# A graph attention layer with layer norm on eight cores: the work ahead of the main loop in another order

## The chip, the cores and the metric

The kernel runs on 8 cores of one Trainium2 chip. Each core has the engines that the profile calls PE (matrix products; PEld is its weight load), DVE (vector engine), ACT (scalar engine), POOL (GpSimd) and SP, which here only issues DMAs. Every engine takes its own instructions in order, and semaphores order them across engines. The metric is the device time in microseconds (us) of the slowest of the eight cores; a verdict rests on the median of several runs.

## The reference, cut to what matters

```python
def _L0_gnn_ref(x, adj, W, b_W, a_vec, b_a):      # x: 8192 x 128, adj: 8192 x 8192 of 0 and 1
    h = x @ W.T + b_W
    a1, a2 = a_vec[:128], a_vec[128:]
    e = (h @ a1)[:, None] + (h @ a2)[None, :] + b_a[0]
    e = jnp.where(e > 0, e, 0.2 * e)
    attention = jax.nn.softmax(jnp.where(adj > 0, e, -9e15), axis=1)
    return attention @ h

def reference(x, adj, W, b_W, a_vec, b_a):
    return layernorm(x + _L0_gnn_ref(x, adj, W, b_W, a_vec, b_a), axis=-1)
```

A score is the sum of a row's and a column's number, and only its sign decides between the two slopes. So the exponential of a score falls into a factor of the row and a factor of the column, and attention becomes products of 0-or-1 masks with scaled rows of x.

## The kernel before, in words

Each core has 1024 rows of the result ("own" rows, 8 blocks of 128) and all 8192 columns as 64 tiles of 128, which go through the kernel in 32 pairs. adj comes transposed as 32-bit integers, 1 MB for a pair, into a ring of 8 (`adj_ring`); x comes in groups. SP issues all loads in one queue: parameters, the first two x loads, pair 0 in two halves (L274, `first_in`), then the pairs one by one (L281). From pair 8 on SP waits until a ring buffer was read (`edge_done`, `act_edge_done`).

For each pair: ACT writes two `sign` arrays of 1024 (own row's score against the column's, L358); DVE, and in part ACT, turns adj into bytes (`edge`, L732 on DVE, L376 on ACT); DVE joins the two into a positive and a negative mask (L737, L742); and for each tile and block PE multiplies the two masks with the tile's scaled x, in a high and a low half-precision part (`parts`, L535 and L537). The scaled x is a product on DVE (L682), the high part a cast on ACT (L371), the low part a difference on DVE (L717). DVE also makes each tile's column scores (L656). Everything runs in the order in which each engine's block of code writes it; pairs reach the main loop on DVE, ACT and PE through semaphores.

Ahead of that loop is the head, which the change touches:

- POOL sets constants. The first DVE steps (L635) make a row of indices in `index_row`; a small PE product (L508) turns it into a column, and DVE compares the two into the identity `ident` (L644).
- When the parameters are in, DVE repeats the vectors (L637) and PE makes W's products (L493 to L496): `w2_row` for column scores (copied by DVE, L639), `w1_col` for the own scores (copied by ACT, L338), and the constant `e0` (L340, L342 on ACT).
- PE turns the first 8 tiles of x (transposes, L515), ACT copies them (`xt_own`, L396), PE multiplies them with `w1_col` (own scores, L501, and as columns, L526), and ACT copies the scores to `s_row` (L382).
- DVE makes the scores of the first tiles, a shift (`tops`), then after ACT's exponentials (L349, L350) the products of pairs 0 and 1 (`first_product`); ACT casts their high parts (L364, `first_high_parts`), DVE takes the low ones (L708, `first_low_parts`).
- Pair 0 is done in two halves on DVE: `first_signs` (L721), `first_edges` (L726), `positive` (L737), `negative` (L742).
- `keep_busy(n)` (L484 to L487) issues n PE products of zeros, whose results nothing reads. L487 is their line.

After the head, the last 6 tiles of all blocks are multiplied block by block, and each block is normalised and stored.

## Time and profile before

| what | value |
|---|---|
| median of 3 runs (lowest, highest) | 155.18 us (155.02, 155.3) |
| the profiled execution's own time | 155.85 us |
| its span on the slowest core (core 5), and on all cores | 154.1 us; 152.6 to 154.1 us |
| busy share of the span on core 5 | PE 89%, DVE 89%, ACT 84%, POOL 7% |
| DMA | 38.82 MB, mean 252 GB/s over the span |

A span runs from a core's first to its last instruction; the time of an execution holds the slowest span and about 1.75 us around it (155.85 less 154.1). A busy share is a mean over the head, the loop and the tail, which have different limits. In a timeline row the first two numbers are start and duration in us; a bracket at the end is the idle time of the engine ahead of it and what ended that.

### The profile page before, as it was taken

To read this page: it belongs to the slowest core of one execution; us is meant where nothing else is said; L and a number is where in the kernel's file an instruction comes from. 1 tells how busy PE (TensorE), PEld (TensorE's weight loads), DVE (VectorE), ACT (ScalarE), POOL (GpSimd) and SP (SyncE) were. 2 spreads that over 40 slices of the span, in tenths; PEclk is the share of its full clock that TensorE was granted. 3 is DMA by queue.
4 is the path that set the end of the run, shared out by engine and by line. 5 is a ranking of instruction groups with operands and counts; after the bars stand their busy time and mean duration, and the time that the engine had idled before them with its cause. 6 is when DMAs were issued, how large, how long until landed. Compare 5 with 4: busy or idle time off the path is not lost.

```text
span 154.1 us, 4200 instructions; the slowest of 8 cores (152.6 to 154.1 us)
## 1 busy us (share of the span) xinstructions
PE 136.5 (89%) x1621; PEld 122.8 (80%) x1621; DVE 136.8 (89%) x356; ACT 129.8 (84%) x178; POOL 11.2 (7%) x26
## 2 busy tenths in 40 slices
PE   6898896979999599999999999999999998999620
PEld 1696785978888589899999999999999997899410
DVE  4359999999999999999996999999999999777880
ACT  3259998998987999999997999998999999536650
POOL 2000100202020000500400030030000000000000
PEclk9999999999999999999999999999999999999995
DMA  5799999999999999999999999999999400000111
GB/s 90 128 314 347 318 295 348 324 326 311 330 320 338 347 323 314 314 338 345 285 322 349 342 321 330 347 340 334 311 332 346 172 17 0 4 0 17 36 55 47
DMA packets 7512, 38.82 MB, mean 252 GB/s; under 512 B 832, under 2 KB 2112, under 8 KB 3520
## 3 DMA queue, kind: packets, MB, share of 16 engines
q1 hardware_dynamic: 7488, 38.51, 76.8%
q8 instruction: 14, 0.23, 0.7%
q14 instruction: 10, 0.08, 0.2%
HBM read 37.98 MB, written 0.52 MB: 250 GB/s over the span
## 4 chain that ended last, share of the span: by engine, by line
DVE 31%; DMA 18%; PE 8%; issue 7%; ACT 5%; DVEq 1%; ACTq 0%; SPq 0%
DMA adj_ring<-adj_t 18%; DVE edge L732 8%; DVE masks L737 6%; DVE parts L717 5%; DVE prod L682 4%; PE psum L537 3%; DVE masks L742 3%; PE psum L535 3%; ACT sign L358 3%; DVE scrap L656 2%; ACT edge L376 1%; DVE y L882 1%; PE psum L574 1%; DVE stats L887 1%; PE psum L570 0%
## 5 line engine op out<-in xcount | busy, mean ns | idle before, releaser
L535 PE MATMUL psum<-parts,masks 128*128 128x258 f16 x512 | 118.3, 273 | 7.3 <-DVE masks L742 4.2
L537 PE MATMUL psum<-parts,masks 128*128 128x129 f16 x1024 | 118.4, 221 | 0.0
L537 PEld LDWEIGHTS psum<-parts,masks 128*128 128x128 fp8e4 x1024 | 99.8, 97 | 6.7
L358 ACT ACTIVATE sign<-s_row,s_neg 128x1024 int8<-128x1024 f32 x63 | 68.4, 1136 | 0.0
L535 PEld LDWEIGHTS psum<-parts,masks 128*128 128x128 fp8e4 x512 | 50.3, 98 | 10.2 <-DVE masks L742 5.0
L732 DVE TENSOR_SCALAR edge<-adj_ring 128x1024 uint8<-128x1024 int32 (+1 forms) x31 | 27.6, 890 | 1.2 <-DMA adj_ring<-adj_t 1.2
L737 DVE SCALAR_TENSOR_TENSOR masks<-edge,sign 128x512 uint32<-128x512 uint32 (+1 forms) x33 | 22.3, 675 | 1.2 <-ACT edge L376 0.4
L376 ACT ACTIVATE edge<-adj_ring,half 128x1024 int8<-128x1024 int32 x19 | 21.6, 1135 | 0.9 <-DMA adj_ring<-adj_t 0.9
L742 DVE SCALAR_TENSOR_TENSOR masks<-edge,masks 128x512 uint32<-128x512 uint32 (+1 forms) x33 | 22.0, 667 | 0.3
L682 DVE TENSOR_TENSOR prod<-x_all,vk 128x1032 f32<-128x1032 f32 (+1 forms) x17 | 19.7, 1161 | 0.1
L717 DVE TENSOR_TENSOR parts<-prod,parts 128x1032 f16<-128x1032 f32 x15 | 18.4, 1224 | 0.0
L371 ACT CAST parts<-prod 128x1032 f16<-128x1032 f32 x15 | 15.8, 1054 | 1.5 <-DVE prod L682 1.5
L656 DVE SCALAR_TENSOR_TENSOR scrap<-x_all,w_row 128x128 f32<-128x128 f32 x60 | 14.3, 284 | 0.0
L328 POOL TENSOR_SCALAR vk<-v,tops 128x16 f32<-128x16 f32 (+1 forms) x8 | 5.7, 708 | 84.4 <-ACT v L350 84.4
L433 ACT ACTIVATE scaled<-psum,u 128x258 f32<-128x258 f32 x8 | 3.8, 476 | 6.2 <-PE psum L537 6.2
L391 ACT ACTIVATE scaled<-x_all 128x1032 f16<-128x1032 f32 x8 | 8.4, 1053 | 0.0
L487 PE MATMUL psum<-busy 128*128 128x512 f16 x15 | 5.9, 516 | 1.4 <-POOL busy L314 1.4
L574 PE MATMUL psum<-wt,num_t 128*128 128x128 f32 x16 | 3.7, 310 | 2.1 <-ACT num_t L439 2.1
L326 POOL COPY x_all<-tops 128x8 f32<-128x8 f32 (+1 forms) x8 | 4.8, 604 | 7.9 <-DVE tops L669 7.9
L861 DVE SCALAR_TENSOR_TENSOR high<-psum,u,scaled 128x129 f32<-128x129 f32 x8 | 2.8, 353 | 2.7 <-ACT scaled L433 2.7
L656 DVE DVE_READ_ACCUMULATOR scrap<-x_all,w_row 128x1 f32 x60 | 4.8, 80 | 0.0
L574 PEld LDWEIGHTS psum<-wt,num_t 128*128 128x128 f32 x16 | 2.4, 190 | 2.7 <-ACT num_t L439 2.7
(95 smaller groups left out, 72.8 us busy)
## 6 DMA issues: line engine op xcount, KB each, us to landing
adj_ring<-adj_t SPq DMA_DIRECT2D x31, 1024.0 KB, 25.9
x_all<-x_groups SPq DMA_DIRECT2D x7, 516.0 KB, 26.9
adj_ring<-adj_t SPq DMA_DIRECT2D x2, 512.0 KB, 8.9
x_all<-x_groups SPq DMA_DIRECT2D x2, 258.0 KB, 4.8
out<-o SPq DMA_DIRECT2D x8, 64.0 KB, 1.6
par<-params SPq DMA_DIRECT2D x1, 128.0 KB, 24.7
par<-params SPq DMA_DIRECT2D x1, 66.0 KB, 2.9
```

Source lines behind the costliest of these rows:

```text
L358: nc.scalar.activation(sign[:, p % SIGN_RING, k * R:(k + 1) * R], s1_row[:], ACT.Sign, bias=s2_neg[:, t:t + 1], scale=-1.0).then_inc(sign_ ...
L371: nc.scalar.copy(quad_parts(q, 0), prod[:, q % PROD_RING, :, :, :]).then_inc(hi_done, 1)
L376: nc.scalar.activation(edge8[:, p % SIGN_RING, R:PAIR * R], adj_ring[:, p % ADJ_RING, R:PAIR * R], ACT.Sign, bias=half[:], scale=-1.0).the ...
L391: nc.scalar.activation(square[:], x_all[:, g * GROUP:(g + 1) * GROUP, :].rearrange("p t d -> p (t d)"), ACT.Square, accum_out=x_sq[:, g:g ...
L535: nc.tensor.matmul(acc_pos(b), mask(0), part(0, 0, PARTS), start=(t == 0), stop=(t == TILES - 1), skip_group_check=True)
L537: last = nc.tensor.matmul(acc_neg(b), mask(1), part(1, lo, lo + DA), start=False, stop=(t == TILES - 1 and lo > 0), skip_group_check=True)
L656: nc.vector.scalar_tensor_tensor(scrap[:, t % SCRAPS, :], x_all[:, t, 0:D], -1.0, w2_row[:], ALU.mult, ALU.mult, accum_out=s2_neg[:, t:t + ...
L682: return nc.vector.tensor_tensor(out, x_all[:, lo:hi, :].rearrange("p t (a d) -> p t a d", a=1).to_broadcast([P, hi - lo, 2, DA]), vk[:, : ...
L717: nc.vector.tensor_tensor(quad_parts(q, DA), prod[:, q % PROD_RING, :, :, :], quad_parts(q, 0), ALU.subtract).then_inc(lo_done, 1)
L732: nc.vector.tensor_scalar(edge[:, p % SIGN_RING, cols], adj_ring[:, p % ADJ_RING, cols], 0.0, float(EDGE), ALU.is_gt, ALU.mult).then_inc(e ...
L737: return nc.vector.scalar_tensor_tensor(masks[:, p % MASK_RING, 0, words], edge32[:, p % SIGN_RING, words], EDGE * WORD, sign32[:, p % SIG ...
L742: return nc.vector.scalar_tensor_tensor(masks[:, p % MASK_RING, 1, words], edge32[:, p % SIGN_RING, words], EDGE * WORD, masks[:, p % MASK ...
```

## The change

The head is written in another order, on four engines; the loop and the tail are the same, and so is SP's queue. What each instruction computes stays, apart from 9 of the 15 `keep_busy` products, which are gone; W's products land in other PSUM banks (7 and 5 for 0 and 1).

- POOL zeroes `index_row` first, where it was last of six.
- PE: the index product stands ahead of W's products, and the one for `e0` behind the transposes. Fillers stand 2, 2, 2 where they stood 5, 1, 2, 1, 6.
- DVE: `ident` comes ahead of the copy of `w2_row`. Both edges and low parts of pair 0 come ahead of its signs, and the own row and column scores (`row_scores`, `own_column_scores`) behind its first negative mask.
- ACT: the exponentials stand between the two copies of turned tiles, `e0` behind these, and both casts ahead of both copies of own scores.
- PE's first tile waits, at its block 6, for the own column scores as well.

```diff
         def _(pool):
+            nc.gpsimd.memset(index_row[:], 0.0).then_inc(index_step, 1)
+            nc.gpsimd.memset(busy[:], 0.0).then_inc(busy_set, 1)
             nc.gpsimd.memset(ones[:], 1.0).then_inc(consts, 1)
-            nc.gpsimd.memset(busy[:], 0.0).then_inc(busy_set, 1)
...
-            nc.gpsimd.memset(index_row[:], 0.0).then_inc(index_step, 1)
...
-            for n in range(2):
+            def turned_tiles(n):
                 act.wait_ge(xt_ps, n + 1)
                 nc.scalar.copy(xt_own[:, n * 512:(n + 1) * 512], psum[:, n, :]).then_inc(xt_sb, 1)
+
+            turned_tiles(0)
             column_factors(0)
+            turned_tiles(1)
+            act.wait_ge(w_ps, 4)
+            nc.scalar.activation(e0[:, 0:1], psum[:, 5, 0:1], ACT.Identity, bias=par[:, COLS + 3:COLS + 4]).then_inc(e0_step, 1)
...
+            first_high_parts(0)
+            first_high_parts(1)
             own_scores_out(0)
-            first_high_parts(0)
             own_scores_out(1)
-            first_high_parts(1)
...
             pe.wait_ge(busy_set, 1)
-            keep_busy(5)
...
+            keep_busy(2)
             pe.wait_ge(consts, 4)
             pe.wait_ge(index_step, 8)
             nc.tensor.matmul(psum[:, 6, 16:17], index_row[:], mean_of[:, 0:1], start=True, stop=True).then_inc(index_ps, 1)
             keep_busy(2)
...
             last.then_inc(s1_col_ps, 1)
-            keep_busy(6)
+            keep_busy(2)
...
                     if t == 0 and b == 6:
                         pe.wait_ge(s1_col_step, 1)
+                        pe.wait_ge(s2_done, GROUP)
...
             first_product(1)
+            first_edges(0)
             first_low_parts(0)
+            first_edges(1)
+            first_low_parts(1)
             dve.wait_ge(s1_sb, 2)
             first_signs(0)
             for k in range(PAIR):
-                first_edges(k)
...
                 if k == 0:
-                    row_scores()
-                    own_column_scores()
                     dve.wait_ge(first_pos, 1)
...
                 if k == 0:
-                    first_low_parts(1)
+                    row_scores()
+                    own_column_scores()
```

DVE's program from the products of pairs 0 and 1 to the main loop, before (`parts` are the low parts, `edge` at L726 the halves of pair 0, L732 pair 1):

```order
L682 TENSOR_TENSOR prod<-x_all,vk 128x516 x2
L708 TENSOR_TENSOR parts<-prod,parts 128x4x129
L721 TENSOR_SCALAR sign<-s_row,s_neg 128x1024
L726 TENSOR_SCALAR edge<-adj_ring 128x1024
L737 SCALAR_TENSOR_TENSOR masks<-edge,sign 128x256
L755 TENSOR_SCALAR s_col<-psum,e,tops 128x8
L761 TENSOR_SCALAR s_neg<-psum 128x4
L742 SCALAR_TENSOR_TENSOR masks<-edge,masks 128x256
L708 TENSOR_TENSOR parts<-prod,parts 128x4x129
L726 TENSOR_SCALAR edge<-adj_ring 128x1024
L737 SCALAR_TENSOR_TENSOR masks<-edge,sign 128x256
L742 SCALAR_TENSOR_TENSOR masks<-edge,masks 128x256
```

The same stretch of DVE's program now (its lines have moved by two or three):

```order
L684 TENSOR_TENSOR prod<-x_all,vk 128x516 x2
L728 TENSOR_SCALAR edge<-adj_ring 128x1024
L710 TENSOR_TENSOR parts<-prod,parts 128x4x129
L728 TENSOR_SCALAR edge<-adj_ring 128x1024
L710 TENSOR_TENSOR parts<-prod,parts 128x4x129
L723 TENSOR_SCALAR sign<-s_row,s_neg 128x1024
L739 SCALAR_TENSOR_TENSOR masks<-edge,sign 128x256
L744 SCALAR_TENSOR_TENSOR masks<-edge,masks 128x256
L757 TENSOR_SCALAR s_col<-psum,e,tops 128x8
L763 TENSOR_SCALAR s_neg<-psum 128x4
L739 SCALAR_TENSOR_TENSOR masks<-edge,sign 128x256
L744 SCALAR_TENSOR_TENSOR masks<-edge,masks 128x256
```

Two edges and a low part stood behind the sign, and stand ahead of it now; nothing was added or dropped.

PE's program from W's products to the column form of the own scores, before (`busy` is a filler, `ident,x_all` a transpose):

```order
L493 MATMUL psum<-par,repeated 128x128
L494 MATMUL psum<-repeated,par 128x128
L495 MATMUL psum<-par 128x1
L496 MATMUL psum<-par,repeated 128x2
L487 MATMUL psum<-busy 128x512
L508 MATMUL psum<-mean_of,index_row 128x1
L487 MATMUL psum<-busy 128x512 x2
L515 MATMUL psum<-ident,x_all 128x128 x4
L519 MATMUL psum<-top_part,mean_of 128x2
L515 MATMUL psum<-ident,x_all 128x128 x4
L487 MATMUL psum<-busy 128x512
L501 MATMUL psum<-xt_own,w_col 128x256 x4
```

PE's program now, from the index product to the same own scores (L494 in its numbering):

```order
L507 MATMUL psum<-mean_of,index_row 128x1
L489 MATMUL psum<-busy 128x512 x2
L511 MATMUL psum<-par,repeated 128x128
L512 MATMUL psum<-repeated,par 128x128
L513 MATMUL psum<-par 128x1
L500 MATMUL psum<-ident,x_all 128x128 x4
L518 MATMUL psum<-top_part,mean_of 128x2
L500 MATMUL psum<-ident,x_all 128x128 x4
L521 MATMUL psum<-par,repeated 128x2
L494 MATMUL psum<-xt_own,w_col 128x256 x4
```

The transposes follow W's products directly; the index product and its two fillers are ahead of these.

## Rows read from the trace of the kernel before

**Rows 1.** Spans and granted clock of three cores.

```profile
core 0: 153.4 us, clock 0.976
...
core 4: 153.2 us, clock 0.981
core 5: 154.1 us, clock 0.987
```

**Rows 2.** Stretches of core 5: length, busy us (instructions), granted clock, DMA share, GB/s.

```profile
18.00:63.00 45.00, 39.76 (x503) 35.95 (x501) 43.91 (x118) 42.07 (x51) 4.78 (x10) 1.00 0.99 324
...
3.00:84.00 81.00, 73.72 (x852) 65.74 (x851) 73.80 (x198) 71.42 (x88) 7.48 (x13) 1.00 0.98 315
84.00:120.00 36.00, 36.00 (x472) 33.74 (x470) 35.71 (x61) 35.16 (x41) 2.62 (x3) 1.00 0.99 332
```

**Rows 3.** Timeline of DVE, edges of pair 18, on cores 5, 4 and 0.

```profile
84.29 0.69 DVE L732 TENSOR_SCALAR edge<-adj_ring 128x1024 uint8<-128x1024 int32 x1 [1.16 <-DMA adj_ring<-adj_t]
...
83.36 0.69 DVE L732 TENSOR_SCALAR edge<-adj_ring 128x1024 uint8<-128x1024 int32 x1 [0.43 <-DMA adj_ring<-adj_t]
...
82.79 0.68 DVE L732 TENSOR_SCALAR edge<-adj_ring 128x1024 uint8<-128x1024 int32 x1
```

**Rows 4.** Core 0: timeline row of pair 18's DMA issue; its us to landing.

```profile
56.64 0.33 SPq L281 DMA_DIRECT2D adj_ring<-adj_t  x1
...
adj_ring<-adj_t SPq DMA_DIRECT2D x1, 1024.0 KB, 25.3
```

**Rows 5.** Cores 0 and 3: timeline, first edges of pair 1, last tile product.

```profile
17.75 0.69 DVE L732 TENSOR_SCALAR edge<-adj_ring 128x1024 uint8<-128x1024 int32 x1
...
141.91 0.28 PE L537 MATMUL psum<-parts,masks 128*128 128x129 f16 x2
...
16.38 0.69 DVE L732 TENSOR_SCALAR edge<-adj_ring 128x1024 uint8<-128x1024 int32 x1
...
141.98 0.28 PE L537 MATMUL psum<-parts,masks 128*128 128x129 f16 x2
```

**Rows 6.** Waits of core 3: waiter, releaser, us in total, times, longest.

```profile
ACT edge L376 <- DMA adj_ring<-adj_t: 2.6, 4, 1.1
...
DVE edge L732 <- DMA adj_ring<-adj_t: 0.9, 3, 0.4
```

**Rows 7.** Timeline of DVE in the head, core 5.

```profile
5.18 0.29 DVE L639 COPY w_row<-psum 128x128 f32<-128x128 f32 x1 [0.95 <-PE psum L493]
...
7.19 0.29 DVE L644 TENSOR_SCALAR ident<-index_row,index_col 128x128 f32<-128x128 f32 x1
...
12.79 0.70 DVE L708 TENSOR_TENSOR parts<-prod,parts 128x516 f16<-128x516 f32 x1 [0.16 <-ACT parts L364]
13.40 0.75 DVE L721 TENSOR_SCALAR sign<-s_row,s_neg 128x1024 int8<-128x1024 f32 x1
14.07 0.69 DVE L726 TENSOR_SCALAR edge<-adj_ring 128x1024 uint8<-128x1024 int32 x1
...
18.01 0.69 DVE L732 TENSOR_SCALAR edge<-adj_ring 128x1024 uint8<-128x1024 int32 x1
```

**Rows 8.** Timeline of ACT in the head, core 5: second copy of own scores.

```profile
12.59 0.68 ACT L382 ACTIVATE s_row<-psum,e 128x512 f32<-128x512 f32 x1
```

**Rows 9.** Timeline of PE in the head, core 5.

```profile
1.35 2.31 PE L487 MATMUL psum<-busy 128*128 128x512 f16 x5 [1.35 <-POOL busy L314]
...
10.05 1.89 PE L501 MATMUL psum<-xt_own,w_col 128*128 128x256 f32 x8
11.78 1.84 PE L526 MATMUL psum<-w_col,xt_own 128*128 128x2 f32 x16
13.49 1.46 PE L487 MATMUL psum<-busy 128*128 128x512 f16 x6
```

**Rows 10.** Core 5: timeline of SP's issue of pair 0; DMA issues, both halves.

```profile
2.12 0.90 SPq L274 DMA_DIRECT2D adj_ring<-adj_t  x2
...
adj_ring<-adj_t SPq DMA_DIRECT2D x2, 512.0 KB, 8.9
```

More of the change, by code:

```diff
@@ L337, in _ @@
             act.wait_ge(w_ps, 3)
-            nc.scalar.copy(w1_col[:], psum[:, 1, 0:P + 1]).then_inc(w1_sb, 1)
-            act.wait_ge(w_ps, 4)
-            nc.scalar.activation(e0[:, 0:1], psum[:, 5, 0:1], ACT.Identity, bias=par[:, COLS + 3:COLS + 4]).then_inc(e0_step, 1)
-            act.wait_ge(e0_step, 1)
-            nc.scalar.activation(e0[:, 1:2], psum[:, 5, 1:2], ACT.Identity, bias=e0[:, 0:1]).then_inc(e0_step, 1)
+            nc.scalar.copy(w1_col[:], psum[:, 5, 0:P + 1]).then_inc(w1_sb, 1)
             def column_factors(r):
@@ L487, in keep_busy @@
                     nc.tensor.matmul(psum[:, 4, 0:BUSY], busy[:, 0:P], busy[:], start=True, stop=True)
-            pe.wait_ge(busy_set, 1)
-            keep_busy(5)
-            pe.wait_ge(params_in, 16)
-            pe.wait_ge(repeats, 1)
-            nc.tensor.matmul(psum[:, 0, 0:D], repeated[:, 1, :], par_part(W_AT), start=True, stop=True).then_inc(w_ps, 1)
-            nc.tensor.matmul(psum[:, 1, 0:P], par_part(W_AT), repeated[:, 0, :], start=True, stop=True).then_inc(w_ps, 1)
-            nc.tensor.matmul(psum[:, 1, P:P + 1], par_part(W_AT), par_part(COLS + 1, 1), start=True, stop=True).then_inc(w_ps, 1)
-            nc.tensor.matmul(psum[:, 5, 0:2], repeated[:, 2, :], par_part(COLS, 2), start=True, stop=True).then_inc(w_ps, 1)
             def own_scores(n):
@@ L502, in own_scores, with turn_tiles @@
                                  start=True, stop=True).then_inc(s1_ps, 1)
-            keep_busy(1)
-            pe.wait_ge(w1_sb, 1)
+            def turn_tiles(n):
+                pe.wait_ge(x_in[n], 16)
+                for k in range(QUAD):
+                    last = nc.tensor.transpose(psum[:, n, k * P:(k + 1) * P], x_all[:, n * QUAD + k, 0:D], ident[:])
+                last.then_inc(xt_ps, 1)
+            pe.wait_ge(busy_set, 1)
+            keep_busy(2)
             pe.wait_ge(consts, 4)
@@ L509, in _ @@
             keep_busy(2)
+            pe.wait_ge(params_in, 16)
+            pe.wait_ge(repeats, 1)
+            nc.tensor.matmul(psum[:, 7, 0:D], repeated[:, 1, :], par_part(W_AT), start=True, stop=True).then_inc(w_ps, 1)
+            nc.tensor.matmul(psum[:, 5, 0:P], par_part(W_AT), repeated[:, 0, :], start=True, stop=True).then_inc(w_ps, 1)
+            nc.tensor.matmul(psum[:, 5, P:P + 1], par_part(W_AT), par_part(COLS + 1, 1), start=True, stop=True).then_inc(w_ps, 1)
             pe.wait_ge(ident_made, 1)
+            turn_tiles(0)
+            pe.wait_ge(first_top, 2)
             pe.wait_ge(w2_sb, 1)
-            for n in range(2):
-                pe.wait_ge(x_in[n], 16)
-                for k in range(QUAD):
-                    last = nc.tensor.transpose(psum[:, n, k * P:(k + 1) * P], x_all[:, n * QUAD + k, 0:D], ident[:])
-                last.then_inc(xt_ps, 1)
-                if n == 0:
-                    pe.wait_ge(first_top, 2)
-                    nc.tensor.matmul(psum[:, 7, 0:2], mean_of[:], top_part[:], start=True, stop=True).then_inc(tops_ps, 1)
-            keep_busy(1)
+            nc.tensor.matmul(psum[:, 7, 0:2], mean_of[:], top_part[:], start=True, stop=True).then_inc(tops_ps, 1)
+            turn_tiles(1)
+            pe.wait_ge(w1_sb, 1)
+            nc.tensor.matmul(psum[:, 5, 0:2], repeated[:, 2, :], par_part(COLS, 2), start=True, stop=True).then_inc(w_ps, 1)
             for n in range(R // 256):
@@ L637, in _ @@
             nc.vector.tensor_copy(repeated[:], par_part(COLS, 3).rearrange("p (k a) -> p k a", a=1).to_broadcast([P, 3, P])).then_inc(repeats, 1)
-            dve.wait_ge(w_ps, 1)
-            nc.vector.tensor_copy(w2_row[:], psum[:, 0, 0:D]).then_inc(w2_sb, 1)
             dve.wait_ge(index_ps, 1)
@@ L644, in _ @@
             nc.vector.tensor_scalar(ident[:], index_row[:], index_col[:, 0:1], None, ALU.is_equal).then_inc(ident_made, 1)
+            dve.wait_ge(w_ps, 1)
+            nc.vector.tensor_copy(w2_row[:], psum[:, 7, 0:D]).then_inc(w2_sb, 1)
             dve.wait_ge(w2_sb, 1)
```

2 lines of the change are left out of this document (added).

## The prediction

> **What bounds the kernel now.** I read first the spans of the cores, then the stretches of the slowest core, then the timelines of DVE, ACT and PE in the head, and last the waits on DMA. The slowest core is core 5 with 154.1 us, 0.7 behind core 0 and 0.9 behind core 4 [rows 1]. In the stretch from 18 to 63 us DVE is busy 43.9 of 45.0 us and PE only 39.8; from 84 to 120 DVE is busy 35.7 of 36.0 [rows 2]. So once the loop runs, DVE is the engine that has no time left, and an earlier start of its loop would move everything behind it one for one, if nothing else held it. But the DMA queues are at a share of 0.98 from 3 to 84 us and 0.99 from 84 to 120 [rows 2]: the adjacency comes as fast as it is going to come, and DVE follows closely behind. Where it catches up, it waits. On core 5 that is at pair 18: its edges start at 84.29 after 1.16 us of waiting for adj_ring; on core 4 the wait is 0.43; on core 0 there is none [rows 3]. How close core 0 is can be worked out: the load of its pair 18 is issued at 56.64 and lands 25.3 us later, at 81.9, and the edges start at 82.79 [rows 3, 4]. Its margin is 0.85 us. An issue that waits 25 us in its queue also says that releasing a ring buffer earlier makes nothing land earlier; the load would just stand longer in the queue.
>
> Two cores of the same execution show what an earlier loop is worth. Core 3 starts the edges of pair 1 at 16.38, core 0 at 17.75, so core 3 is 1.37 us ahead when the loop begins. Its last tile product starts at 141.98, that of core 0 at 141.91 [rows 5]. The lead is gone, and core 3's waits say where: its ACT waited 2.6 us and its DVE 0.9 us for adjacency [rows 6]. That is the pattern I expect of the change.
>
> **The change part by part.** First what it does to the start of the loop, on core 5.
>
> POOL and PE, identity. Before, `w2_row` was copied at 5.18 to 5.47 us, and the scores of the first tiles had to let the identity go first, which ended at 7.48 [rows 7]. With the index row zeroed first and its product ahead of W's, the identity falls into the time in which PE waits for the parameters, and the scores can start right behind `w2_row`, near 5.5: 1.9 us earlier. The transposes move by about as much, as they waited for the same identity. Behind the identity, at 7.48, is where they would stay if the new order failed, so the gain of this part lies between 0 and 1.9; I take 1.9 since the row of `w2_row` needs nothing of the identity.
>
> ACT, own scores. Their second half was copied at 12.59 to 13.27 [rows 8]. It moves 1.9 us forward with the transposes, and about 0.8 back, for one more cast (0.6) and the two small `e0` steps that now stand ahead of it: 12.2.
>
> DVE, pair 0. The sign started at 13.40 and the loop (edges of pair 1) at 18.01, which is 4.61 us [rows 7]. Two edges at 0.69 and one low part at 0.70 leave that stretch [rows 7]: 4.61 - 0.69 - 0.69 - 0.70 = 2.53. When can the sign start? The edges of pair 0 now stand ahead of it, and the second half of pair 0 is what they wait for. Both halves are issued from 2.12 to 3.02 us and take 8.9 to land [rows 10], so the second is there at 11.5 to 12.0. Taking 12.0, an edge and a low part give 12.0 + 0.69 + 0.70 = 13.4, later than the own scores at 12.2, which are therefore hidden by 1.2 us. The loop starts at 13.4 + 2.5 = 15.9: 2.1 us earlier on core 5. That is the head's gain. The added wait for the half holds up everything behind it on DVE, but only until a moment at which the sign started before anyway. The wait added on PE, for the own column scores at block 6 of the first tile, holds the tile products behind it; the two column steps take under half a us on DVE behind the first negative mask, and six blocks of PE stand ahead, so I count nothing.
>
> PE, fillers. Nine of 15 products go. They cost nobody anything: the last six end at 14.95 [rows 9], when the first edges, which run from 14.07 to 14.76 [rows 7], have just been made and no mask yet. What they may hold up is the clock. The granted clock is 1.00 in all stretches [rows 2], but the first five fillers of 512 columns take 2.31 us together, some 0.43 from start to start, and the last six take 1.46, some 0.21 [rows 9]: the first is the level of 1.2 GHz, the second that of 2.4. Own scores and column products ran at the higher one, in 1.89 and 1.84 us [rows 9], after PE had been at work with few gaps. If both ran at the lower level, they would take 1.89 and 1.84 longer. The own scores would come at 14.1 instead of 12.2 and cost 0.7; the column products would cost up to 1.8 more, but stand behind two mask steps: the head's gain would fall from 2.1 to between 0 and 1.3. The upper bound is that nothing is lost. I take no loss, as the nearer rows are those at the higher level.
>
> The Trainium skill, TensorE: Matmul & The Clock Gate, Part 1: The HAM clock gate, says that the half clock is the default, that sustained work lifts it, and that an idle PE falls back. By this rule the change would pay for fewer fillers with own scores and first tile products at half speed, and the sum of the head would be that lower one. The trace agrees that the first fillers ran at half and the last ones at full speed; no run here shows the head with fewer of them.
>
> So the head gives 2.1 us on core 5, and the loop does not keep it. Core 5 waited 1.16 us at pair 18 and will wait 1.16 + 2.1 there; its end does not move. Core 4 likewise. Core 0 keeps its margin of 0.85 us and no more. In the profiled execution the sum is therefore 155.85 - 0 = 155.85. The median of the runs shown is 155.18, 0.67 less, which is about what core 5 lay behind core 0 (0.7) [rows 1]. So I read the timed runs as executions whose slowest core looks like core 0: 155.18 less the 1.75 around the span is 153.4. Such a core can gain up to 0.85, but then the slowest core is one that waits already, like core 4 at 153.2, which would leave 0.2. Between 0.2 and 0.85 I take 0.4, nearer to the waiting core, since cores 3, 4 and 5 all wait: 155.18 - 0.4 = 154.8.
>
> **The rivals.** One: the adjacency takes everything back, and the time stays at 155.0 to 155.3. Core 3 speaks for it, whose 1.37 us were worth nothing at the last tile product [rows 5]; against it, that a core with a margin, as core 0, must gain something.
>
> Two: in timed runs the loads come earlier than under the profiler, no core waits at pair 18, and most of the head's gain shows: 0.9 to 1.3 us, so 153.9 to 154.3. The 0.67 us between the profiled execution and the median speak for it; the DMA share of 0.98 speaks against much room.
>
> Three, slower: PE enters the loop at 1.2 GHz and stays there. Before, six fillers ran until 14.95 [rows 9]; now two stand there, so PE is idle longer ahead of the first tile product. Tile products at half speed take twice as long. PE has 45.0 - 39.8 = 5.2 us of idle time between 18 and 63 us [rows 2]. Each us of loop at the low level costs 0.5, so below some 10 us at the low level nothing is lost; that is the point from which it decides. At 14 us the cost is 7 - 5.2 = 1.8: 157.0. The own scores at the lower level would eat up the earlier start too. Against it: tile products are dense from the first on, and fillers as dense were at the higher level.
>
> That the change does not do what it says is hardly a rival here: the order is written out by hand.
>
> **How the numbers follow.** A difference of up to 0.2%, 0.31 us, cannot be told from none with this kernel. The forecast, a part of the head's gain kept, has 0.5, with a range of its own of 154.5 to 155.0; three quarters of that lie below 154.87, so 0.37 of faster and 0.13 of no change. Rival one has 0.27, nearly all of it no change, 0.02 of it slower. Rival two has 0.15, all faster. Rival three, with whatever else would make the head worse, has 0.08. Faster is 0.37 + 0.15 = 0.52, same 0.13 + 0.25 = 0.38, slower 0.02 + 0.08 = 0.10. The range from 154.0 to 155.4 takes in rival one and most of rival two, and leaves rival three out.
>
> **What would show it.** Right: the scores of the first tiles start near 5.5 us, DVE waits for the second half of pair 0 and not for own scores, the edges of pair 1 start at 15.5 to 16.2 on most cores, and more cores than before show DVE or ACT waiting for adj_ring, most of all at pair 18, by up to 3 us. Last tile products then lie only a few tenths earlier. Wrong: own scores or column products with starts twice as far apart, a sign that waits for `s_row`, or a PE without its idle time between 18 and 63 us. If edges start 2 us earlier and the last tile products too, the loads had more room than I read from core 0's margin. If loads land earlier with an earlier issue, my reading of the queue was wrong.

## The result, and the profile after

The changed kernel took 153.77 us (median of 7 runs, 153.39 to 154.27) against 155.18 for the kernel before in the same measurement (7 runs, 154.66 to 155.64): a ratio of 0.991, 95% interval 0.9885 to 0.9933. A ratio, here and below, is estimated from the runs of both kernels and can lie up to 0.3% from that of the two medians. That is 1.41 us faster where 0.4 was forecast, and below the range of 154.0 to 155.4. The direction was right, the size was not.

The spans of three cores after the change (us from first to last instruction, mean granted clock), as in [rows 1]:

```profile
core 0: 152.0 us, clock 0.981
...
core 4: 151.2 us, clock 0.964
core 5: 150.9 us, clock 0.968
```

Core 5, the slowest before with 154.1, is now the quickest; core 0 is the slowest. Stretches of core 5 after (length, busy us of PE, PEld, DVE, ACT, POOL, granted clock, DMA share, GB/s), answering [rows 2]:

```profile
3.00:18.00 15.00, 13.83 (x70) 11.76 (x71) 11.45 (x36) 10.51 (x19) 1.09 (x3) 0.90 0.97 289
18.00:63.00 45.00, 41.63 (x527) 37.90 (x526) 44.04 (x121) 42.79 (x51) 5.06 (x9) 0.99 0.99 327
3.00:84.00 81.00, 76.46 (x871) 69.46 (x872) 76.48 (x204) 74.30 (x91) 8.06 (x13) 0.98 0.99 323
84.00:120.00 36.00, 36.00 (x475) 33.96 (x473) 36.00 (x59) 35.65 (x43) 2.21 (x3) 1.00 0.97 328
```

DVE still has no time left from 18 us on (44.0 of 45.0, then all of 36.0). The loads are as dense as before, but moved 323 GB/s from 3 to 84 us where they moved 315. DVE's head on core 5, with the names of [rows 7]:

```profile
3.85 0.28 DVE L644 TENSOR_SCALAR ident<-index_row,index_col 128x128 f32<-128x128 f32 x1
4.88 0.29 DVE L646 COPY w_row<-psum 128x128 f32<-128x128 f32 x1 [0.75 <-PE psum L511]
5.21 0.29 DVE L658 SCALAR_TENSOR_TENSOR scrap<-x_all,w_row 128x128 f32<-128x128 f32 x1
...
10.62 0.69 DVE L728 TENSOR_SCALAR edge<-adj_ring 128x1024 uint8<-128x1024 int32 x1 [1.27 <-DMA adj_ring<-adj_t]
...
13.05 0.75 DVE L723 TENSOR_SCALAR sign<-s_row,s_neg 128x1024 int8<-128x1024 f32 x1
...
15.70 0.69 DVE L734 TENSOR_SCALAR edge<-adj_ring 128x1024 uint8<-128x1024 int32 x1
16.77 0.69 DVE L739 SCALAR_TENSOR_TENSOR masks<-edge,sign 128x512 uint32<-128x512 uint32 x1 [0.37 <-ACT edge L371]
```

The identity is done at 4.13 us, before PE has made W's first product, for which DVE then waits 0.75 us; the scores follow `w_row` at once, and the loop (edges of pair 1) starts at 15.70, where it started at 18.01. The mean over the cores went from 17.67 to 15.47 us. New is the last row: the first mask of pair 1 waits for ACT. PE and ACT on the same core, answering [rows 8, 9]:

```profile
7.79 3.76 PE L494 MATMUL psum<-xt_own,w_col 128*128 128x256 f32 x8
11.34 2.01 PE L527 MATMUL psum<-w_col,xt_own 128*128 128x2 f32 x16
13.21 0.59 PE L489 MATMUL psum<-busy 128*128 128x512 f16 x2
14.97 0.29 PE L536 MATMUL psum<-parts,masks 128*128 128x258 f16 x1 [1.17 <-DVE masks L744]
```

```profile
11.65 0.69 ACT L377 ACTIVATE s_row<-psum,e 128x512 f32<-128x512 f32 x1 [1.02 <-PE psum L494]
12.37 3.23 ACT L353 ACTIVATE sign<-s_row,s_neg 128x1024 int8<-128x1024 f32 x3
15.50 1.13 ACT L371 ACTIVATE edge<-adj_ring,half 128x1024 int8<-128x1024 int32 x1
```

The own scores took 3.76 us where they took 1.89: the lower of PE's two levels. ACT waited 1.02 us for them, and behind their copy it does three signs and the edge of pair 1, for which DVE then waits. On core 0, the slowest now, the lower level held DVE itself: the column products took 3.41 us where they took 1.84, and DVE's own row and column scores, which stand ahead of pair 0's second mask, waited for them:

```profile
11.86 3.41 PE L527 MATMUL psum<-w_col,xt_own 128*128 128x2 f32 x16
```

```profile
15.38 0.29 DVE L757 TENSOR_SCALAR s_col<-psum,e,tops 128x8 f32<-128x8 f32 x1 [0.63 <-PE psum L527]
```

This core's loop started last of the eight, at 16.45. At pair 18, the place of [rows 3], after on cores 5 and 0:

```profile
81.00 0.68 DVE L734 TENSOR_SCALAR edge<-adj_ring 128x1024 uint8<-128x1024 int32 x1
```

```profile
81.93 0.69 DVE L734 TENSOR_SCALAR edge<-adj_ring 128x1024 uint8<-128x1024 int32 x1 [0.19 <-DMA adj_ring<-adj_t]
```

No wait on core 5, which waited 1.16 and was to wait 3.3; 0.19 on core 0. Pair 18 landed at 80.89 us (mean of the cores) where it had landed at 82.72. The last tile products stand 1.83 us earlier in the mean: on core 5 at 140.14, before at 143.41.

**One sum for the whole kernel.** On cores 0, 1, 2, 6 and 7 of the kernel before, the last tile product starts 124.23 us after the edges of pair 1, to 0.02 us. So what a core loses in the loop is that distance less 124.23, and the starts of DVE's edges from pair to pair, set against a core that loses nothing, tell where. Means over the 8 cores of each profiled execution, us (a row's group of two products starts 0.06 ahead of the very last product, which is meant here):

```
kernel (measurement)   loop   lost between pairs    last tile  pair 18
                       start  1-2   2-9   9-31      product    lands
before (first)         17.67  0.00  0.03  0.35      142.30     82.72
after  (first)         15.47  0.55  0.13  0.08      140.47     80.89
b_again (before)       17.50  0.01  0.29  0.58      142.61     82.97
a_again (after)        15.95  0.30  0.69  1.39      142.58     83.28
a_third (after)        15.95  0.27  1.00  0.69      142.15     82.71
b_cut88                17.37  0.00  0.00  0.00      141.59     78.45
a_cut88                16.07  0.33  0.28  0.00      140.92     78.94
a_cut88b               15.91  0.46  0.05  0.00      140.67     79.00
a_warm88               15.91  0.23  0.40  0.00      140.78     78.25
v_xact                 18.86  0.71  0.00  0.04      143.84     82.47
```

In the first measurement the head gave 2.20 us, the new wait for ACT took 0.55, and the loads took 0.21, less than the 0.38 that they took before.

### The profile page after: what moved, and what is told of

The parts are those of the page before. It is cut to its first block, busy times and chain, and to the rows that moved or that the text cites. A ratio compares the mean times of both kernels' runs of the same rounds, so it can differ in the third digit from the quotient of the medians.

```text
span 152.0 us, 4184 instructions; the slowest of 8 cores (150.9 to 152.0 us)
## 1 busy us (share of the span) xinstructions
PE 138.3 (91%) x1612; PEld 126.0 (83%) x1612; DVE 137.3 (90%) x356; ACT 129.9 (85%) x178; POOL 12.5 (8%) x26
## 4 chain that ended last, share of the span: by engine, by line
DVE 31%; DMA 17%; PE 8%; ACT 7%; issue 6%; DVEq 1%; ACTq 0%; SPq 0%
DMA adj_ring<-adj_t 17%; DVE edge L734 8%; DVE masks L739 6%; DVE parts L719 5%; DVE prod L684 4%; ACT sign L353 4%; PE psum L538 3%; PE psum L536 3%; DVE masks L744 3%; ACT edge L371 2%; DVE scrap L658 2%; DVE y L885 1%; PE psum L576 1%; DVE stats L890 1%; ACT parts L366 1%
## 5 line engine op out<-in xcount | busy, mean ns | idle before, releaser
L536 PE MATMUL psum<-parts,masks 128*128 128x258 f16 x512 | 119.7, 275 | 3.2 <-DVE masks L744 3.0
L538 PE MATMUL psum<-parts,masks 128*128 128x129 f16 x1024 | 119.7, 223 | 0.0
L538 PEld LDWEIGHTS psum<-parts,masks 128*128 128x128 fp8e4 x1024 | 100.8, 98 | 7.5 <-issue 0.3
L536 PEld LDWEIGHTS psum<-parts,masks 128*128 128x128 fp8e4 x512 | 50.9, 99 | 5.0 <-DVE masks L744 4.4
L327 POOL TENSOR_SCALAR vk<-v,tops 128x16 f32<-128x16 f32 (+1 forms) x8 | 6.7, 836 | 82.7 <-ACT v L345 82.7
L489 PE MATMUL psum<-busy 128*128 128x512 f16 x6 | 3.1, 614 | 1.5 <-POOL busy L314 1.5
```

What stands on the lines that cost most here:

```text
L536: nc.tensor.matmul(acc_pos(b), mask(0), part(0, 0, PARTS), start=(t == 0), stop=(t == TILES - 1), skip_group_check=True)
L538: last = nc.tensor.matmul(acc_neg(b), mask(1), part(1, lo, lo + DA), start=False, stop=(t == TILES - 1 and lo > 0), skip_group_check=True)
```

## The experiments

Theory at the start: the head's gain is what the forecast said, and how much of it is kept is set by when the adjacency lands. Rivals: the changed head itself makes the loads quicker; only a part of the change does the work; PE's level in the head sets the end. Names that begin with a are the changed kernel, with b the kernel before. The five later measurements were on five chips, and on all of them the kernel before took 156.0 to 156.24 us.

**b_again, late3, dve_only, no_dve** (kernel before 156.04). b_again is the kernel before unchanged, for its trace. late3 is the changed kernel with its head's gain given back by spare products:

```diff
+            for spare in (num, high, scaled[:, :, 0:DA])[:3]:
+                spare = spare[:, :, :].rearrange("p (a b) d -> p a b d", a=2)
+                nc.vector.tensor_tensor(spare, prod[:, 0, 0:2, :, :], prod[:, 0, 2:4, :, :], ALU.mult)
             dve.wait_ge(s1_sb, 2)
             first_signs(0)
```

dve_only is the kernel before with the new DVE order alone, and with PE's wait that belongs to it; no_dve is the changed kernel with DVE's old order. The lines that differ, for dve_only (no_dve is the reverse of those on DVE):

```diff
+                        pe.wait_ge(s2_done, GROUP)
...
+            first_edges(0)
             first_low_parts(0)
+            first_edges(1)
+            first_low_parts(1)
...
-                first_edges(k)
...
-                    row_scores()
-                    own_column_scores()
...
-                    first_low_parts(1)
+                    row_scores()
+                    own_column_scores()
```

b_again: 

> The kernel before, unchanged, profiled once more. Theory L (the end follows the start of the DVE loop; the profiled execution that I predicted from merely had late loads): the loads of pair 18 land on average 0.7 us or more earlier than the 82.7 us (mean of the eight cores) of that execution, and at most one or two cores wait there for adj_ring. Theory A (the loads land earlier in the changed kernel because its loop starts and releases earlier): the mean landing of pair 18 is within 0.4 us of 82.7 again, with three or more cores waiting.

late3: 

> The changed kernel with three spare DVE products (516 elements each, about 0.65 us, results never read) ahead of the first sign, so that the DVE loop starts about 1.9 us later, near where it did before; nothing else differs. Theory L: the time comes back to 155.0 to 155.7, the loads of pair 18 still land at 80.5 to 81.5 on average, and no core waits for them. Theory A: the loads move back to 82.4 to 83.0 on average. A third possibility (the time comes from something else in the head, for example an earlier start of PE or ACT): the time stays below 154.4.

dve_only: 

> The kernel before with the new DVE order of pair 0 alone (both edges and low parts ahead of the sign, own scores behind the first negative mask); POOL, PE and ACT keep the old order. The second cast on ACT ends near 13.8 us, so the second low part ends at 14.4 and the loop starts near 17.0, 1.0 us earlier than before. Theory L: 154.2 to 154.6. Theory A: the same loads as before, so 155.0 to 155.3.

no_dve: 

> The changed kernel with the old DVE order of pair 0; POOL, PE and ACT keep the new one. The sign waits for the own scores at about 12.3 to 12.9 us instead of 13.3, and the 4.6 us behind it stay, so the loop starts at about 17.2, 0.5 us earlier than before. Theory L: 154.6 to 154.9. If the order on PE and ACT is what counts: 154.0 or less.

Measured: late3 156.44 (ratio 1.0013, 0.9978 to 1.0048), dve_only 156.18 (1.0018, 0.9982 to 1.0054), no_dve 156.17 (0.9983, 0.9951 to 1.0015). Loop starts were 17.64, 17.12 and 17.15 in the mean, b_again's 17.50. None of the three can be told from the kernel before, and all three lie above every time expected of them, as does the kernel before on this chip. Pair 18 landed at 82.40 to 82.98 us in the mean of these four traces, where theory L wanted it 0.7 us or more earlier; that fits theory A, which the next measurement decides. Each half alone gives about 0.4 us of earlier loop; both together give 1.55 (a_again, on another chip, against b_again), as one would expect if the sign needs both its edges out of the way and its own scores early. But without the changed kernel beside them these runs cannot say whether the whole change would have shown here either.

**a_again, a_warm, a_light, b_light** (kernel before 156.13). a_again is the changed kernel unchanged. a_warm has six more fillers:

```diff
+            keep_busy(1)
             pe.wait_ge(ident_made, 1)
             turn_tiles(0)
...
+            keep_busy(1)
             turn_tiles(1)
...
-            keep_busy(2)
+            keep_busy(6)
```

a_light and b_light leave a quarter of each load from pair 8 on unread:

```diff
-                    sp.dma_start(adj_ring[:, p % ADJ_RING, :], adj_t[p]).then_inc(adj_in[p % ADJ_RING], 16)
+                    cols = PAIR * R if p < ADJ_RING else LIGHT * PAIR * R // 4
+                    sp.dma_start(adj_ring[:, p % ADJ_RING, 0:cols], adj_t[p, :, 0:cols]).then_inc(adj_in[p % ADJ_RING], 16)
```

a_again: 

> The changed kernel, unchanged, timed and profiled once more, because its first profile has loads 1.8 us earlier at pair 18 (80.9 us on average, against 82.4 to 83.0 in the profiles of before, of the late start and of the two halves of the change). Theory E (its first measurement met an execution with quicker loads; as a rule they land near 82.5 whatever the head does): pair 18 lands at 82.2 to 83.0 on average, most cores wait there, and the gain is at most 0.5%. Theory W (the whole change makes the loads quicker): 80.5 to 81.3 again, and the gain is 0.7 to 1.1% as first measured.

a_warm: 

> The changed kernel with six more fillers: one behind W's products, one between the transposes, six instead of two behind the column products. If own scores then run at the higher level (1.9 us and not 3.8), the column scores come in time on every core and the loop of the latest core starts up to 0.6 us earlier; if the adjacency sets the end, the time stays within 0.2% of the changed kernel all the same. If the lower level of PE costs time in the loop: 0.3 us or more faster than the changed kernel.

a_light: 

> The changed kernel with a quarter of each adjacency load from pair 8 on left out (older entries of the ring are read in its place, so the result is another one); from there on loads can limit nothing. It is to be read against the same cut in the kernel before. If the adjacency is what takes back the head's gain: 2.0 us or more faster than the cut kernel before, since the mean start of the loop is 2.2 us earlier. If something else takes it back (PE at its lower level, ACT): 1.0 us or less.

b_light: 

> The kernel before with the same quarter of each load from pair 8 on left out. The waits for adj_ring from pair 8 on go; where before waits 0.4 to 1.2 us at pair 18 that much comes off, so 0.3 to 1.0 us faster than before. If loads did not limit before, no change beyond 0.2 us.

Measured: a_again 156.15 (0.9974, 0.9946 to 1.0002), so here the whole change is worth 0.4 us at the middle of its interval and cannot be told from nothing. Its loop started at 15.95, 1.55 ahead of b_again's, but its pair 18 landed at 83.28, and the loop lost 2.4 us: the last tile products stand 0.03 us ahead of b_again's (the only trace of the whole kernel before that was taken later, on another chip). This is what the forecast described, an earlier loop that waits for adjacency. And the loads were not quicker with the changed head: that rival falls. a_warm 156.16 (0.9977, 0.9951 to 1.0002): the own scores' copy ended at 11.2 to 11.6 us on six cores, where a_again's ended at 12.2 or later on seven, and the time is the same: with loads this late the level in the head did not show. a_light and b_light took 203 and 204 us, since on three cores the old data in the ring led into the program's path for rows without edges; they say nothing.

**a_cut97, b_cut97, a_cut75, b_cut75** (kernel before 156.24). To take the loads away without that, the last columns of each pair from pair 1 on are not loaded and are ones, written once by POOL; KEEP is 1984 of 2048 columns, or 1536:

```diff
-                    sp.dma_start(adj_ring[:, p % ADJ_RING, :], adj_t[p]).then_inc(adj_in[p % ADJ_RING], 16)
+                    sp.dma_start(adj_ring[:, p % ADJ_RING, 0:KEEP], adj_t[p, :, 0:KEEP]).then_inc(adj_in[p % ADJ_RING], 16)
...
+            for k in range(1, ADJ_RING):
+                nc.gpsimd.memset(adj_ring[:, k, KEEP:], 1).then_inc(filled, 1)
```

a_cut97: 

> The changed kernel with the last 64 of 2048 columns of each load from pair 1 on left out (POOL writes ones there once, so the result is another one): 3% fewer bytes, so pair 18 should land about 2 us earlier, as in the change's first measurement. To be read against the same cut in the kernel before. If quicker loads are what let the head's gain through there: 0.6 to 1.0% faster than that. If the change's gain does not depend on the loads: 0.1 to 0.4% faster, as in the second measurement.

b_cut97: 

> The kernel before with the same 64 columns left out. Its waits for adj_ring at pair 18 go, most of 0.2 to 0.6% faster than before; then its DVE loop, started near 17.7 us, sets the end.

a_cut75: 

> The changed kernel with a quarter of each load from pair 1 on left out (ones written there once). No load can limit any more, neither before pair 8 nor behind it. If the adjacency alone takes back the head's gain: 1.2 to 1.5% faster than the same cut of the kernel before (the mean loop starts 2.2 us earlier). If PE's lower level or ACT takes a part: 0.9% or less.

b_cut75: 

> The kernel before with the same quarter left out: 0.3 to 0.8% faster than before, no more than with 3% left out by over 0.3%, since its late loop is the bound once no load is.

Measured: a_cut97 155.37 (0.9939, 0.9912 to 0.9965), b_cut97 155.94 (0.9976, 0.9949 to 1.0002), a_cut75 155.04 (0.9899, 0.9867 to 0.993), b_cut75 157.89 (1.0095, 1.0061 to 1.0129). With 3% less to load, pair 18 of the changed kernel lands at 81.86, and its time is 0.6% below the kernel before, though its head is no earlier than a_again's (loop at 16.01). Against b_cut97 it is 0.4% less, which is what a_cut97's expectation gave to a gain that does not depend on loads. The traces say why it is so little: 3% did not free the changed kernel's loop, which lost 1.42 us in the mean (0.48 between pairs 1 and 2, where it waits for ACT, and 0.94 behind that), while b_cut97 lost nothing on any core. b_cut75 is 1% slower than the kernel before, where 0.3 to 0.8% faster was expected, and a_cut75 lies 1.8% below b_cut75. These comparisons of a with b are not clean: POOL's memsets stood in the way of the head, so that the loops of b_cut97 and b_cut75 started at 18.18 and 19.72, which makes the lead of a too large. POOL and DVE at the start of b_cut75, core 0:

```profile
1.59 3.60 POOL L323 MEMSET adj_ring<- 128x512 int32 x7
1.69 3.55 DVE L640 TENSOR_SCALAR index_row<-index_row 128x64 f32<-128x64 f32 x7 [1.69 <-POOL index_row L321]
```

The seven index steps took 3.55 us beside the memsets. What b_cut75 does show: with loads out of the way the last tile product stands 124.21 to 124.25 us behind the loop's start on all eight cores, however late the loop begins. The head is then worth its full length, less what ACT takes: a_cut75 lost 0.71 us in the mean, all of it between pairs 1 and 2.

**a_third, v_xact, a_cut88, b_cut88** (kernel before 156.21). KEEP is 1792 here, and POOL's memsets stand behind all that POOL does in the head. They still ran beside DVE's small `vk` step, which took 1.53 us on core 2 of a_cut88 where it takes 0.23. v_xact has the first two loads of x in ACT's queue:

```diff
-            x_load(0)
-            x_load(1)
...
+            for r in range(2):
+                lo, hi = RANGES[r]
+                nc.scalar.dma_start(x_all[:, lo:hi, :].rearrange("p t d -> p (t d)"),
+                                    x_groups[0, :, lo * DA:hi * DA]).then_inc(x_in[r], 16)
```

a_third: 

> The changed kernel once more, nothing edited. What is open is why the adjacency landed 1.8 us earlier in its first measurement (pair 18 at 80.9 us, mean of the cores, against 82.7 in the kernel before). Theory: how quick the loads are belongs to the session and not to the order of the head, and it decides how much of the head's 2.2 us is kept. Then with a kernel before near 155.2 us and pair 18 near 81 the gain is 0.7 to 1.1%; with a kernel before near 156.1 and pair 18 at 82.4 or later it is 0 to 0.5%. Rival: the changed head itself makes the loads quicker; then pair 18 lands near 81 and the gain is about 0.9% whatever the kernel before takes.

v_xact: 

> The changed kernel with the first two loads of x issued by ACT in its own queue instead of SP's, so that SP issues the adjacency about 1 us earlier. Theory (the end of the loop waits for adjacency, and its queue is what holds): pair 18 lands 0.5 to 1.5 us earlier and the time falls 0.3 to 0.9% below the changed kernel of the same call. Rival: the first loads share the same 16 DMA engines whatever queue they stand in, x lands later and the head's scores and products with it; pair 18 lands at the same time, the loop starts up to 1 us later, and the time is the same or up to 0.5% longer.

a_cut88: 

> The changed kernel with an eighth of each adjacency load from pair 1 on left out (columns 1792 to 2048 of each pair are ones written once by POOL, behind all else that POOL does in the head), so that the output is another. Theory (adjacency takes the head's gain back): with loads out of the way no core waits at pair 18, the last tile product stands 124.2 us behind the loop's start on every core but for up to 0.9 us where own scores come late, and the time is 1.3 to 2.2 us (0.8 to 1.4%) below the kernel before with the same loads left out. Rival (something else in the loop takes the gain, ACT or PE's clock): the difference of the two stays at 0.4% or less, and the last tile product stands 125 to 126.5 us behind the loop's start.

b_cut88: 

> The kernel before with the same eighth of each adjacency load left out. Theory: no core waits for adjacency, the last tile product stands 124.2 us behind the loop's start on every core, and the time is 0.2 to 0.9 us below the kernel before. Rival: excess over 124.2 us stays on some cores although the loads are earlier.

Measured: a_third 156.15 (1.0012, 0.9985 to 1.0038), once more no gain where pair 18 lands at 82.71. Its core 0 started the loop at 15.82 and its last tile products at 142.65. In its waits (waiter, releaser, us in total, times, longest) and at pair 18 one sees where the lead went:

```profile
ACT edge L371 <- DMA adj_ring<-adj_t: 2.6, 3, 1.4
DVE masks L739 <- ACT edge L371: 2.0, 7, 0.6
DVE edge L734 <- DMA adj_ring<-adj_t: 1.1, 3, 0.5
```

```profile
83.31 0.69 DVE L734 TENSOR_SCALAR edge<-adj_ring 128x1024 uint8<-128x1024 int32 x1 [0.32 <-DMA adj_ring<-adj_t]
```

ACT waits for the loads, DVE's masks for ACT's edges and DVE's own edges for the loads: 2.0 + 1.1, less 0.4 of waiting for ACT that core 0 of b_cut88 has too without losing anything, are the 2.7 us that this core loses. The same three rows of core 0 in the first measurement:

```profile
ACT edge L371 <- DMA adj_ring<-adj_t: 1.0, 2, 0.8
...
DVE masks L739 <- ACT edge L371: 0.7, 3, 0.3
...
DVE edge L734 <- DMA adj_ring<-adj_t: 0.2, 1, 0.2
```

a_cut88 154.2 (0.9864, 0.9825 to 0.9903) and b_cut88 155.6 (0.9959, 0.9929 to 0.9989). With an eighth of the loads gone on both sides, on a chip where the change was worth nothing, it is worth 1.4 us, or 0.9%: the size of the first measurement. In the expected range of 1.3 to 2.2, at its low end; the rival's 0.4% is out. The two traces alone show less of it: their loops start 1.30 us apart in the mean and their last tile products 0.67, as a_cut88 loses 0.62 and b_cut88 nothing. Core 0 of b_cut88 and core 4 of a_cut88 lose nothing, and the distance is the same though the loops start 1.47 us apart; first edges and last tile products of the two:

```profile
17.43 0.69 DVE L737 TENSOR_SCALAR edge<-adj_ring 128x1024 uint8<-128x1024 int32 x1
...
141.59 0.28 PE L542 MATMUL psum<-parts,masks 128*128 128x129 f16 x2
```

```profile
15.96 0.69 DVE L739 TENSOR_SCALAR edge<-adj_ring 128x1024 uint8<-128x1024 int32 x1
...
140.10 0.28 PE L543 MATMUL psum<-parts,masks 128*128 128x129 f16 x2
```

141.59 - 17.43 = 124.16 and 140.10 - 15.96 = 124.14. The theory's detail was too clean, though: other cores of a_cut88 lose up to 1.0 us, some of it to ACT's edge between pairs 1 and 2 and some (0.28 in the mean) to the loads of pairs 3 to 7, which an eighth less does not bring early enough.

v_xact 157.25 (1.0075, 1.0047 to 1.0102), slower than the kernel before, and by 0.7% than a_third: its rival came true, with more than the 0.5% it gave. Issued from ACT, the two x loads took 6.8 us to land (median) instead of 4.7, here first v_xact, then a_third, core 4 (out<-in, queue, count, KB, median us to landing):

```profile
x_all<-x_groups ACTq DMA_DIRECT2D x2, 258.0 KB, 6.8
```

```profile
x_all<-x_groups SPq DMA_DIRECT2D x2, 258.0 KB, 4.7
```

The second landed at 9.6 to 11.3 us instead of 6.6 to 7.2 (all cores), the loop started 2.91 later, and pair 18 landed 0.24 earlier, although its issue stood at 58.5 instead of 56.1 in the mean. So neither the first issues, 0.93 us earlier, nor pair 18's own, 2.3 us later, moved its landing by much; that the queue's rate decides rests on this one run. Of the 2.91 us that the head lost, the end lost 1.69, since the loop hardly waits for loads any more (0.04 us instead of 1.69) and waits for ACT instead (0.71 instead of 0.27).

**a_cut88b, a_warm88** (kernel before 156.0). The fillers of a_warm on top of a_cut88, to price PE's level with the loads mostly out of the way; the edits are those shown.

a_cut88b: 

> The changed kernel with an eighth of each adjacency load from pair 1 on left out, as in a_cut88, as the other side of a comparison with a_warm88. Both theories: as in a_cut88, a ratio to the kernel before near 0.986; on four or five cores the second copy of own scores ends at 12.6 us or later, and there DVE's first mask of pair 1 stands up to 0.94 us late, by ACT's signs and edge behind that copy.

a_warm88: 

> As a_cut88b, with six more fillers: one behind W's products, one behind the first four transposes, four more ahead of the first tile. Theory (PE's low level makes own scores late, and ACT's signs behind them hold the mask of pair 1): the second copy of own scores ends at 11.2 to 11.6 us on most cores, the mean loss between pairs 1 and 2, 0.33 us in a_cut88, falls below 0.15, and the time is 0.1 to 0.4% below a_cut88b. Rival (the loads of pairs 0 and 1 alone set the head's end, and the loss between pairs 1 and 2 follows from when they land): the loss stays at 0.3 or so and the time within 0.1% of a_cut88b; the fillers may cost up to 0.4 us where they stand in the way of the transposes.

Measured: a_cut88b 154.41 (0.9887, 0.9841 to 0.9933), a_warm88 154.18 (0.9879, 0.9836 to 0.9923). Core 4 of a_cut88b, own scores on PE, their second copy on ACT, edge and first mask of pair 1 on DVE:

```profile
8.70 3.76 PE L499 MATMUL psum<-xt_own,w_col 128*128 128x256 f32 x8
...
12.56 0.69 ACT L381 ACTIVATE s_row<-psum,e 128x512 f32<-128x512 f32 x1 [1.02 <-PE psum L499]
...
15.93 0.69 DVE L739 TENSOR_SCALAR edge<-adj_ring 128x1024 uint8<-128x1024 int32 x1
17.68 0.69 DVE L744 SCALAR_TENSOR_TENSOR masks<-edge,sign 128x512 uint32<-128x512 uint32 x1 [1.06 <-ACT edge L375]
```

and of a_warm88:

```profile
7.97 1.97 PE L499 MATMUL psum<-xt_own,w_col 128*128 128x256 f32 x8
...
10.46 1.26 ACT L381 ACTIVATE s_row<-psum,e 128x512 f32<-128x512 f32 x2
...
15.48 0.69 DVE L741 TENSOR_SCALAR edge<-adj_ring 128x1024 uint8<-128x1024 int32 x1
16.26 0.69 DVE L746 SCALAR_TENSOR_TENSOR masks<-edge,sign 128x512 uint32<-128x512 uint32 x1
```

The fillers lift the level (3.76 to 1.97 us), the copy ends at 11.72 instead of 13.25, and the wait of 1.06 us for ACT is gone on this core. Over the cores the loss between pairs 1 and 2 halves, from 0.46 to 0.23 (expected below 0.15). But the loop starts no earlier (15.91 in both: pair 0's landing holds it), and the loads of pairs 3 to 7 take 0.40 instead of 0.05. The time moved by 0.15%, less than the intervals. So the level makes ACT late. That its price hardly reaches the end because the loads stand right behind it fits the two columns, but a difference within the intervals does not show it.

No variant beat the changed kernel on the work in full.

## Why the prediction was wrong, step by step

**What bounds the kernel: right.** DVE has no time left and the adjacency follows close behind. The distance of 124.23 us on every core that waits for nothing, and a_cut97 with 3% less to load, show both.

**The head, 2.1 us on core 5: right in size.** 2.31 there, 2.20 in the mean; on later chips 1.55 (a_again against b_again), where pair 0's second half was in at 11.74 us in the mean instead of 11.44. Identity and scores came as worked out (5.21 where "near 5.5" was said), the sign at 13.05 instead of 13.4. On core 5 DVE waited 1.27 us for the first half of pair 0 already; the second half's edges started at 11.84 instead of 12.0, and the two steps took 1.21 us up to the sign instead of 1.39, so that the sum came out a little shorter.

**Own scores hidden, clock at nothing: wrong.** The copy's end at 12.2 was met (12.34 on core 5), but by luck: PE ran the own scores at the lower level, one of the prediction's own signs of being wrong, and they started 2.26 us earlier (7.79 after 10.05), which paid for it. The prediction had bounded that at 0.7 us and taken zero. On core 0 the column products at that level cost 0.63 us of DVE's time as well, within the bounds that it gave. What it did not see is who else waits: it followed the own scores only to DVE's sign, while ACT's three signs (3.23) and edge (1.13) stand behind the same copy. DVE's first mask of pair 1 comes on time only if the loop starts 3.6 us or more after the copy's end; on core 1 of the changed kernel 15.30 follows 12.62 by 2.7, and the mask waits:

```profile
15.30 0.69 DVE L734 TENSOR_SCALAR edge<-adj_ring 128x1024 uint8<-128x1024 int32 x1
17.04 0.69 DVE L739 SCALAR_TENSOR_TENSOR masks<-edge,sign 128x512 uint32<-128x512 uint32 x1 [1.05 <-ACT edge L371]
```

This cost 0.55 us of the 2.20 in the mean. The Trainium skill, TensorE: Matmul & The Clock Gate, Part 1: The HAM clock gate, was cited for a half clock that only sustained work lifts; with fewer fillers the own scores did run at 1.2 GHz (3.76 us from end to end on five cores), and with a_warm88's at 2.4 on six, so the trace agrees with the page in this; but on core 5 PE had work with hardly a gap from 2.98 us on, and at 7.79 the level was still the lower one, so that being at work alone did not lift it there. The row of the kernel before that the prediction preferred to it was the wrong neighbour.

**The adjacency takes back all but 0.4: the step that failed, as a size.** The mechanism is there: a_again and a_third show an earlier loop waiting for loads until their last tile products stand 0.03 and 0.46 us ahead of b_again's, and taking an eighth of the loads away turns no gain into 1.4 us. But the margin was read from one execution, whose pair 18 landed at 82.72 in the mean, and which with 155.85 us lay above each of the 7 timed runs of that kernel. In the changed kernel's first measurement pair 18 landed at 80.89, and loads took 0.21 us in the mean instead of nearly everything. So 1.41 us were kept where the sum had 0.4, and the sign that the prediction had named came: the edges start 2.20 us earlier and the last tile products 1.83, so the loads had more room than it read from core 0's margin of 0.85. The prediction had the hint: it saw the 0.67 us between the profiled execution and the median, and laid them to core 5 alone instead of to the loads. "Loads come earlier in timed runs" was rival two, at 0.15, with 153.9 to 154.3. Its time came, a little better; its reason is not shown, since the execution with the early loads is a profiled one, which took 153.77 as the median did. That the time fell at all owes something to luck: on two later chips the same change cannot be told from none.

**Rival three, PE at its lower level in the loop: did not come.** The granted clock from 18 to 63 us is 0.99, and PE keeps 3.4 us of idle time there. **Rival one** is what the two later chips that timed the change show.

**What stays open.** Why the loads were 1.8 us quicker in the first measurement. The changed head doesn't make them so (a_again and a_third land at 83.28 and 82.71), nor does an earlier or later issue (v_xact). On five chips later on the kernel before took 156.0 to 156.24 us, and which chip the first measurement had isn't known; that chip or occasion set it is argued, not shown. For the same reason the gain of 0.9% is that measurement's; on two later chips it was 0.26% and -0.12%, and neither's interval touches the first's.

## What to carry to other kernels

Where a loop follows its loads closely, the value of an earlier start is the distance to the next landing, and one profiled execution gives that distance only as well as it resembles the timed ones: compare its time with theirs first, and let the range take in loads as early as the difference allows. Find the distance that a core without waits keeps from a mark at the head to a mark at the end; whatever a core exceeds it by is its waits, and where the excess grows names them. When a result is moved, follow all its readers to the first instruction that waits for them: here ACT's work behind a copy mattered on most cores, and on the slowest one DVE's wait for the column products.

## What was unexpected of the hardware

The index steps of DVE took 1.57 us for seven in the kernel before, and 3.55 with POOL's seven memsets of 128x512 running beside them (3.60 us). The kernel before, core 0:

```profile
1.68 1.57 DVE L635 TENSOR_SCALAR index_row<-index_row 128x64 f32<-128x64 f32 x7 [1.68 <-POOL index_row L319]
```

The Trainium skill, SBUF — State Buffer, Who interferes with whom, says that DVE and GpSimd share a second pair of ports, and that where a DVE instruction uses both pairs, as a `tensor_scalar` can, whoever issues first holds the shared pair for the whole instruction and the other blocks. A DVE that keeps the pace of the memsets, half a us each, agrees with that; in which mode the steps ran no run here shows. The changed kernel has a little of it too: there the memset of `busy`, as wide as these, runs beside the first index step, and the seven take 1.86 us on core 0.

In these traces PE's level in the head is better read from durations than from the clock's column. On core 5 after, the stretch from 3 to 18 us has a granted clock of 0.90, and on core 0, where the own scores took the same 3.76 us, the column says 1.00 for the same stretch:

```profile
3.00:18.00 15.00, 14.73 (x63) 12.48 (x64) 11.00 (x35) 9.99 (x18) 0.57 (x2) 1.00 0.94 282
```
